# Rows of 7 of 104 edge chunks picked by TensorE from a bf16 split in SBUF, not gathered by DMA

## The chip, the cores and the metric

One core of a Trainium2 chip. The time is the device time of one execution in microseconds (us). Inputs and outputs lie in DRAM (HBM).

## The reference

A graph of 3,125 nodes with 128 features and 53,125 edges sorted by destination. Two residual layers; the first is the one that matters here:

```
h = relu(layernorm(x))
messages = h[src] * edge_weight[:, None]           # 53,125 rows of 128 f32
agg = full(-1e9).at[dst].max(messages)             # maximum per destination
agg = where(agg == -1e9, 0, agg)
x = x + mlp((1 + eps) * h + agg)                   # two 128x128 products, leaky relu
h = relu(layernorm(x))
4 times: h' = gru(segment_sum((h' @ weight[l])[src], dst), h')
out = x + (h' + h)
```

## The kernel before

**Stages.** The kernel normalises the nodes (25 tiles of 128 rows) and stores `h1_dram`, runs over the edges, then runs the MLP by tiles, then four GRU layers in which the segment sum is a dense product: messages (`parts`) times a matrix of edge counts (`counts`, uint8) that the edge stage has filled. TensorE (PE), VectorE (DVE), ScalarE (ACT), GpSimd (POOL) and the DMA queue of SyncE (SP) each have an instruction list written out by hand in order, tied by semaphores. The stages follow one another on each engine.

**The edge stage** (`edges`). The edges are walked by 128 partitions at once, in two halves. A chunk is 512 edges: 4 steps of the walk by 128 partitions. There are 104 chunks, four to a turn (`DEPTH` = 4), 26 turns; `first_turns` = 13. Everything that belongs to a chunk is in a ring of four buffers. For a chunk c:
- POOL (L442 to L452) waits until the maxima of chunk c - 4 are done (`maxed`) and its indices are there (`idx_ready`), then issues 4 indirect DMAs (L450), each fetching 128 rows of 512 bytes from `h1_dram` into `rows`.
- ACT (`step`, L567) makes one-hot matrices of the sources for the counts (L560, L564), waits for the gather, copies the indices of chunk c + 4 (L574), and scales the four sets of rows by the edge weights in place (L577).
- DVE (`turn`, L865) makes one-hot matrices of destinations by comparing an fp16 iota with a value per partition (`hot`, L881, 128x500 into bf16), takes the running maxima along the walk (`maximum`, L894), and adds the counts of both halves v = 0, 1 of the chunk to `counts` (`add_counts`, L904). The maxima form a chain: every one needs that before it. Once a turn it does some steps for one tile of nodes (L843, L849, L857, L862).
- PE (`step`, L631) multiplies the one-hots for the counts, two matmuls of 128x500 for each half v, and once a turn two for `nodes_of_tile` (L647).
- SP (`runs_sp`, L399) stores the maxima of the chunk to `run_dram`.

**Single events.** After turn 12 comes the seam of the halves (`seam_spread_pe`, which waits for the last maxima of the half, and a few operations after it, L660 to L676, L962 to L1008). Behind turn 16 and behind turn 18 PE and ACT turn and multiply the GRU weights (`folds`, L1298 to L1318; `turned` is bank 7, the products go to banks 3 to 6). Turns are run in hardware loops (`Fori`) with a body of one turn.

Of the kernel before, what the change touches and what calls it, by code (L numbers as in the profile page):

```python
# [6 lines left out]
P = 128  # L7
# [15 lines left out]
WIN = 20  # L23
DEPTH = 4
# [38 lines left out]
def gnn_kernel(nc, x, src, dst, edge_weight, w1, b1, w2, b2, eps, weight, w_ih, w_hh, b_ih, b_hh, out):  # L63
# [9 lines left out]
    with ExitStack() as ctx:  # L73
# [26 lines left out]
        parts = sb("parts", [P, pl.tiles, 2, P], F32R)  # L100
        high = sb("high", [P, 2, 4, P], F32)
        shared = sb("shared", [P, 2, 12 * P], F32)
        with ExitStack() as inner:
            second, rows_stored, h2, folds = mlp(nc, pl, w, sems, xT, weight, x, h1_dram, run_dram, x1_dram, h2_dram, fold_dram,
                                          shared, banks, inner, "", edge_sems)
            with ExitStack() as innermost:
                first = edges(nc, pl, w, counts, x, src, dst, edge_weight, w1, b1, w2, b2, eps, weight, w_ih, w_hh,
                              b_ih, b_hh, h1_dram, run_dram, banks, innermost, edge_sems, folds)
            with ExitStack() as innermost:
                third, start = layers(nc, pl, w, sems, counts, xT, parts, high, fold_dram, x1_dram, h2_dram, out,  # L110
                                      rows_stored, shared, banks, innermost, "", None, edge_sems, h2)
            run_together(nc, first, second, start, third)
# [4 lines left out]
        with nc.If(odd > 0):  # L117
            one_by_one = (src, dst, edge_weight)
            clear_semaphores(nc, sems)
            general_maxima(nc, pl, w, counts, one_by_one, h1_dram, run_dram, banks)  # L120
            with ExitStack() as inner:
                second, rows_stored, _, _ = mlp(nc, pl, w, sems, xT, weight, x, h1_dram, run_dram, x1_dram, h2_dram,
                                             fold_dram, shared, banks, inner, "general_")
                run_alone(nc, second)
            with ExitStack() as inner:
                third, _ = layers(nc, pl, w, sems, counts, xT, parts, high, fold_dram, x1_dram, h2_dram, out,
                                  rows_stored, shared, banks, inner, "general_", one_by_one)
                run_alone(nc, third)
# [40 lines left out]
def edges(nc, pl, w, counts, x, src, dst, edge_weight, w1, b1, w2, b2, eps, weight, w_ih, w_hh, b_ih, b_hh,  # L169
          h1_dram, run_dram, banks, ctx, sems, folds):  # L170
# [20 lines left out]
    GX = pl.groups  # L191

# [5 lines left out]

    src_walk = sb("src_walk", [P, RUN], I32)
# [61 lines left out]
    odd_found = sb("odd_found", [P, 5], F32)  # L261
    row_tmp = sb("row_tmp", [P, T], F32)
# [4 lines left out]
    countP, nodeP, termP, weightP = banks[0:2], banks[2], banks[3:5], banks[5:8]  # L267

# [58 lines left out]
    odd_cleared = sem("odd_cleared")  # L327

# [70 lines left out]
    def runs_sp(sp):  # L399
        by_walk = [run_dram[h * (MID + 1):h * (MID + 1) + MID, :].rearrange("(p k) f -> p k f", p=P) for h in range(2)]  # L400

        def step(h, c, u):
            b = u % DEPTH
            sp.wait_ge(maxed, 4 * c + 4)
            k = 4 * c - h * HALF
            to = by_walk[h][:, k:k + 4, :] if isinstance(c, int) else by_walk[h][:, bass.ds(k, 4), :]
            sp.dma_start(to, runs_b[:, b, :, :]).then_inc(stored[b], 16)
        for c in range(DEPTH):
            step(0, c, c)
        for h, a, b in ((0, 1, first_turns), (1, first_turns, turns)):  # L410
            with sp.Fori(a, b) as i:
                for u in range(DEPTH):
                    step(h, DEPTH * i + u, u)
        for b in range(DEPTH):
            sp.wait_ge(stored[b], 16 * turns)
        sp.wait_ge(zero_out, 16)
        sp.wait_ge(small_in, 16 * 9)
        sp.wait_ge(b2_in, 48)

    def edges_pool(pool):  # L420
# [35 lines left out]
        def some_turns(a, b):  # L456
            with pool.Fori(a, b) as i:
                for u in range(DEPTH):
                    step(DEPTH * i + u, u + DEPTH)

        some_turns(1, first_turns + 1)
        for u in range(DEPTH):
            step(DEPTH * (first_turns + 1) + u, u + DEPTH)
            if u == 0:
                seam_rows_pool(pool, 0)
        some_turns(first_turns + 2, first_turns + 3)
        for u in range(DEPTH):
            step(DEPTH * (first_turns + 3) + u, u + DEPTH)
            if u == 0:
                seam_back_pool(pool, 0)  # L470
        some_turns(first_turns + 4, turns)
# [31 lines left out]
    def edges_act(act):  # L503
# [63 lines left out]
        def step(c, u, more):  # L567
            b = u % DEPTH
            hot_sources(c, u)
            act.wait_ge(gathered[b], 16 * (c - b) + 64)  # L570
# [5 lines left out]
            for j in range(4):  # L576
                ins = nc.scalar.activation(rows[:, b, j, :], rows[:, b, j, :], ACT.Copy,  # L577
# [10 lines left out]
        for c in range(DEPTH):  # L588
            step(c, c, True)
        def some_turns(a, b):  # L590
            with act.Fori(a, b) as i:
                weights(i)
                sources(i)
                for u in range(DEPTH):
                    step(DEPTH * i + u, u + DEPTH, True)

        some_turns(1, first_turns + 4)
        folds.turned_act(act)
        some_turns(first_turns + 4, first_turns + 6)
        folds.folded_act(act)  # L600
        some_turns(first_turns + 6, turns - 1)
        weights(turns - 1)
        sources(turns - 1)
        for u in range(DEPTH):
            step(R - DEPTH + u, u + DEPTH, False)

    def edges_pe(pe):
# [23 lines left out]
        def step(c, u):  # L631
            for v in range(2):
# [7 lines left out]
                mm.then_inc(cnt_ready, 1)  # L640

# [11 lines left out]
        def some_turns(a, b):  # L653
            with pe.Fori(a, b) as i:
                for u in range(DEPTH):
                    step(DEPTH * i + u, u + DEPTH)
                    if u == 0:
                        nodes_of_tile(i - 1)
# [19 lines left out]
        some_turns(1, first_turns)  # L678
        pe.wait_ge(terms_out, 3)
        pe.wait_ge(w_done, 4)  # L680
        seam_spread_pe(0)
        some_turns(first_turns, first_turns + 1)
        seam_carry_pe(0)
        some_turns(first_turns + 1, first_turns + 4)
        pe.wait_ge(seam_done, 1)
        folds.turned_pe(pe)
        some_turns(first_turns + 4, first_turns + 6)
        folds.folded_pe(pe)
        some_turns(first_turns + 6, turns)
# [7 lines left out]
    def edges_dve(dve):  # L697
# [167 lines left out]
        def turn(i, first, seam_waits=False):  # L865
# [10 lines left out]
            for u in range(DEPTH):  # L876
# [50 lines left out]
                if not first and u == 1:  # L927
                    count_of_tile(i - 1)

        turn(0, True)  # L930
        with dve.Fori(1, first_turns) as i:
            turn(i, False)
        with dve.Fori(first_turns, first_turns + 1) as i:
            turn(i, False, True)
        seam_chain_dve(dve, 0)
        rows_known_dve(dve, 0)
        with dve.Fori(first_turns + 1, first_turns + 2) as i:
            turn(i, False)
        seam_dve(dve, 0)
        with dve.Fori(first_turns + 2, turns) as i:  # L940
            turn(i, False)
# [71 lines left out]
def mlp(nc, pl, w, sems, xT, weight, x, h1_dram, run_dram, x1_dram, h2_dram, fold_dram, shared, banks, ctx, tag="",  # L1013
# [281 lines left out]
    turned, products = banks[7], [banks[3], banks[4], banks[5], banks[6]]  # L1295
# [287 lines left out]
def layers(nc, pl, w, sems, counts, xT, parts, high, fold_dram, x1_dram, h2_dram, out, rows_stored, shared, banks, ctx, tag="",  # L1583
# [9 lines left out]

    wide = sb("wide", [P, RING, FIVE, W], F32R)
# [501 lines left out]
```

## Time and profile before

| | us |
|---|---|
| median of 3 runs | 1050.18 (1045.24 to 1051.59) |
| the profiled execution | 1047.71, its span 1046.1 |

Over the span PE was busy 66%, DVE 65%, ACT 63% and POOL 42%, at a mean granted clock of TensorE of 0.77. The edge stage takes about the first half of the span; the layers the rest, with hardly any DMA traffic. In the views below times are microseconds from the start of the span unless marked ns. A group's line names the source line, engine, operation, what it writes and reads with shapes, then count, busy time, mean, and the idle time just before it with what ended it. "issue" stands for time in which an engine waited for nothing that the profile shows. In the windows PEclk is the granted clock of TensorE as a share of 2.4 GHz.

### The profile page before, as it was taken

How to read it: one execution, taken by the hardware profiler on the slowest of the kernel's cores; microseconds unless marked ns; L12 is line 12 of the kernel's file. 1: busy time of each engine (PE TensorE's matmuls, PEld its weight loads, DVE VectorE, ACT ScalarE, POOL GpSimd, SP SyncE). 2: the span in 40 equal slices, each digit the busy share in tenths (PEclk: the TensorE clock that was granted, in tenths of full speed). 3: DMA queues.
4: the chain of work that ended last, by engine and by line, in shares of the span. 5: the costliest groups of instructions: out<-in, count | busy, mean ns of one | idle time of the engine just before them, and what ended most of it. 6: DMA issues, size and time to landing. Idle time of an engine off the chain costs nothing.

```text
span 1046.1 us, 13095 instructions
## 1 busy us (share of the span) xinstructions
PE 693.2 (66%) x2499; PEld 420.5 (40%) x2499; DVE 678.1 (65%) x1844; ACT 655.6 (63%) x1479; POOL 442.2 (42%) x464
## 2 busy tenths in 40 slices
PE   1254444445454444554455789999999999999992
PEld 1011111111111111111112578778777877787771
DVE  8787787777778777787776864446444644464424
ACT  5876676666666665766663786656565656565630
POOL 2777777777777777777777400000000000000002
PEclk9975556555555555655555999999999999999996
DMA  6533333333333333333334520000000000000024
GB/s 184 151 111 103 103 102 101 103 108 105 103 101 103 103 101 103 102 104 108 103 102 129 153 62 1 0 1 8 1 1 1 8 0 0 0 8 1 1 61 125
DMA packets 58998, 74.87 MB, mean 72 GB/s; under 512 B 11426, under 2 KB 36736, under 8 KB 58963
## 3 DMA queue, kind: packets, MB, share of 16 engines
q1 hardware_dynamic: 44722, 45.27, 13.6%
q0 software_dynamic: 14240, 29.19, 10.8%
q8 instruction: 15, 0.25, 0.1%
q14 instruction: 21, 0.16, 0.1%
HBM read 39.67 MB, written 34.58 MB: 71 GB/s over the span
## 4 chain that ended last, share of the span: by engine, by line
PE 41%; POOL 25%; issue 18%; DVE 7%; ACT 3%; DMA 3%; POOLq 1%; SPq 1%; DVEq 0%; ACTq 0%
PE bank L1736 26%; POOL rows L450 25%; PE bank L1753 2%; PE bank L1758 2%; PE bank L1754 2%; PE bank L1755 2%; PE bank L1757 2%; PE bank L1756 2%; DMA rows<-h_rows,idx 1%; PE bank L638 1%; DVE xs_run L894 1%; DMA counts<-x_rows 1%; PE bank L1176 1%; ACT rows L577 1%; ACT xs_run L519 1%
## 5 line engine op out<-in xcount | busy, mean ns | idle before, releaser
L450 POOL DMA_INDIRECT rows<-h_rows,idx x416 | 400.9, 964 | 146.2 <-issue 123.1
L638 PE MATMUL bank<-hot_cnt,hot_src 128*128 128x500 bf16 x416 | 202.7, 589 | 289.3 <-DVE hot_cnt L881 271.7
L1736 PE MATMUL bank<-wide,parts 128*128 128x448 f32 x1372 | 288.3, 368 | 0.4 <-ACT parts L1684 0.4
L1736 PEld LDWEIGHTS bank<-wide,parts 128*128 128x128 f32 x1372 | 256.2, 188 | 25.3 <-issue 7.8
L894 DVE SCALAR_TENSOR_TENSOR xs_run<-xs_run,now,rows 128x128 f32<-128x128 f32 x415 | 141.1, 340 | 112.0 <-ACT rows L577 111.7
L1710 ACT CAST wide<-counts 128x1344 fp32r<-128x1344 uint8 x140 | 182.2, 1312 | 44.8 <-PE bank L1736 40.6
L638 PEld LDWEIGHTS bank<-hot_cnt,hot_src 128*128 128x128 bf16 x416 | 27.0, 108 | 454.6 <-DVE hot_cnt L881 208.4
L2043 POOL TENSOR_TENSOR counts<-counts 128x512 f32<-128x512 f32 x5 | 7.1, 1456 | 437.3 <-DMA counts<-x_rows 437.3
L881 DVE TENSOR_SCALAR hot_cnt<-iota_count,now 128x500 bf16<-128x500 f16 x416 | 145.8, 372 | 0.0
L904 DVE TENSOR_TENSOR counts<-bank,counts 128x500 f32 x208 | 140.2, 674 | 6.4 <-PE bank L638 0.2
L1716 DVE CAST wide<-counts 128x896 fp32r<-128x896 uint8 x140 | 85.5, 628 | 79.3 <-PE bank L1736 79.1
L577 ACT ACTIVATE rows<-rows,w_now 128x128 f32<-128x128 f32 x416 | 132.4, 388 | 6.8 <-DMA rows<-h_rows,idx 6.8
L560 ACT ACTIVATE hot_src<-iota_src,src_now 128x128 bf16<-128x128 bf16 x416 | 131.6, 387 | 3.0
L574 ACT COPY idx<-src_walk 128x4 int32 (+1 forms) x100 | 19.2, 192 | 143.1 <-DMA rows<-h_rows,idx 143.1
L1782 DVE SCALAR_TENSOR_TENSOR shared<-bank,bhhc,shared 128x448 f32<-128x448 f32 x28 | 19.1, 683 | 113.8 <-ACT shared L1773 113.8
L564 ACT ACTIVATE hot_src<-hot_src,ones_col 128x512 bf16<-128x512 bf16 x104 | 75.1, 722 | 3.4
L1773 ACT ACTIVATE shared<-bank,bsum 128x448 f32<-128x448 f32 x28 | 17.8, 635 | 69.7 <-PE bank L1758 69.7
L647 PE MATMUL bank<-dst_walk,at_part 128*128 128x209 f32 x100 | 40.0, 555 | 0.0
L647 PEld LDWEIGHTS bank<-dst_walk,at_part 128*128 128x128 f32 x100 | 33.6, 336 | 9.3 <-issue 6.7
L1776 ACT ACTIVATE shared<-shared,bihc 128x448 f32<-128x448 f32 x28 | 18.8, 670 | 24.8 <-DVE shared L1785 24.8
L1788 DVE TENSOR_TENSOR shared<-xT,shared 128x448 f32<-128x448 f32 x28 | 17.5, 626 | 20.6 <-ACT shared L1776 20.6
L1753 PE MATMUL bank<-shared,fold_now 128*128 128x448 f32 x56 | 25.9, 543 | 5.4 <-DVE shared L1785 5.4
(195 smaller groups left out, 646.4 us busy)
## 6 DMA issues: line engine op xcount, KB each, us to landing
run_rows<-xs_run SPq DMA_DIRECT2D x104, 256.0 KB, 2.1
rows<-h_rows,idx POOLq DMA_INDIRECT x416, 2.6
xs_run<-in_x_dram SPq DMA_DIRECT2D x6, 256.0 KB, 5.1
h_rows<-xs_run SPq DMA_DIRECT2D x6, 256.0 KB
shared<-h_rows SPq DMA_DIRECT2D x6, 256.0 KB, 4.3
xr<-in_x_dram SPq DMA_DIRECT2D x6, 256.0 KB, 4.2
x_rows<-xr SPq DMA_DIRECT2D x6, 256.0 KB, 3.6
h_rows<-h SPq DMA_DIRECT2D x6, 256.0 KB, 2.4
```

The costliest lines, as they stand in the source:

```text
L450: pool.indirect_dma_start(out=rows[:, b, j, :], out_offset=None, in_=h1_dram, in_offset=bass.IndirectOffsetOnAxis(ap=idx[:, b, j:j + 1], a ...
L560: ins = nc.scalar.activation(hot_src[:, u % 2, j, :], iota_src[:, :], ACT.Abs, bias=src_now[:, 4 * (u % DEPTH) + j:4 * (u % DEPTH) + j + 1])
L564: nc.scalar.activation(hot_src[:, u % 2, :, :], hot_src[:, u % 2, :, :], ACT.Relu, bias=ones_col[:, 0:1], scale=-1.0).then_inc(src_ready, 1)
L577: ins = nc.scalar.activation(rows[:, b, j, :], rows[:, b, j, :], ACT.Copy, scale=w_now[:, 4 * b + j:4 * b + j + 1])
L638: mm = nc.tensor.matmul(countP[v][:, 0:TW], hot_src[:, u % 2, 2 * v + j, :], hot_cnt[:, 2 * v + j, :], start=(j == 0), stop=(j == 1))
L647: mm = nc.tensor.matmul(nodeP[:, 0:HALF + 1], at_part[:, h, :], dst_walk[:, h, :], start=(h == 0), stop=(h == 1))
L881: ins = nc.vector.tensor_scalar(hot_cnt[:, j, :], iota_count[:, :], now[:, 1, k:k + 1], None, ALU.is_equal)
L894: nc.vector.scalar_tensor_tensor(out=runs_b[:, u, j, :], in0=runs_b[:, pu, pj, :], scalar=now[:, 2, 4 * u + j:4 * u + j + 1], in1=rows[:, ...
L904: nc.vector.tensor_tensor(win, countP[v][:, 0:TW].rearrange("p (t d) -> p t d", d=WIN), win, ALU.add).then_inc(cnt_added, 1)
L1710: nc.scalar.copy(wide[:, slot_of(c, j), 0:3, :], counts[:, FIVE * j:FIVE * j + 3, c * W:(c + 1) * W]).then_inc(act_wide, 1)
L1716: nc.vector.tensor_copy(wide[:, slot_of(c, j), 3:FIVE, :], counts[:, FIVE * j + 3:FIVE * j + FIVE, c * W:(c + 1) * W]).then_inc(dve_wide, 1)
L1736: mm = nc.tensor.matmul(aP[c % 2][:, 0:W], parts[:, t, k, :], wide[:, slot_of(c, j), t % FIVE, :], start=(t == 0 and k == 0), stop=(t == T ...
```

## The change

A lot is three turns, 12 chunks (`LOT` = 3). Turns 4 to 24 are seven lots; turns 0 to 3 and 25 stand alone. In each lot the last chunk (place 2, u = 3) isn't gathered: POOL skips it, and `rows` of it come from PE.
- **Once, in turns 1 to 3** (the loads in turn 0): SP loads the normalised rows back (`h_rest`, which lies in `xT`; 7 DMAs, 1.6 MB), behind the first store. ACT and DVE split them in groups of four tiles into three bf16 parts whose sum is the fp32 value (`split`): two ACT copies and two DVE subtractions of 128x512 for each of the 7 groups, one chunk after another.
- **In each lot**: DVE prepares the chunk's source indices (`few_sources`), PE spreads them to all partitions with 4 small fp32 matmuls (`spread_few`), ACT copies the result to fp16 (`src_wide`). Then DVE makes 25 one-hot matrices of 128x512, one per tile of nodes (`hot_nodes`, a ring of five, `HOTS` = 5), four behind chunk 2 of the lot and three behind each of chunks 3 to 9 (`at_lot`). PE follows one chunk later with 12 matmuls per tile (`pick_rows`: 4 sets of 128 edges by 3 parts, 128 columns each), adding up in bank 7 over all 25 tiles; one tile stands between the two halves of a chunk's counts, the others behind the second. ACT scales the picked rows from PSUM into `rows`.
- `fold_turned` comes behind turn 15, not 16; `turned` moves to bank 3 and the products to banks 4, 5, 6, 3. Loop bodies now hold a lot, except for turns 1 to 3 on PE and POOL; some turns are written out. `parts` is now allocated by `layers`, and `h_parts` (25 KB per partition) by `edges`.

```diff
+LOT = 3
+HOTS = 5
...
+    split_turns = range(1, LOT + 1)
+    lots = [*range(LOT + 1, first_turns, LOT), *range(first_turns, turns - LOT, LOT)]
+    at_lot = {2: range(0, 4), **{k: range(3 * k - 5, 3 * k - 2) for k in range(3, 10)}}
...
+    h_rest = xT.rearrange("p (t f) -> p t f", f=P)
+    h_parts = h_parts_mem[:, 0:3, :, :]
+    hot_node = shared[:, 1, :].bitcast(BF16)[:, 0:HOTS * 512].rearrange("p (s e) -> p s e", s=HOTS)
+    src_wide = small[:, 0:256].bitcast(FP16)
+    pickP = banks[7]
...
+            if c == 0:
+                for g in range(GX):
+                    for n, a, k in x_spans(g):
+                        sp.dma_start(h_rest[0:n, a:a + k, :], h1_dram[P * a:P * a + n * k, :].rearrange(
+                            "(t p) f -> p t f", p=n)).then_inc(h_in_again, 16)
...
+        def turn(i, place, after_first=None):
+            for u in range(DEPTH):
+                if (place, u) == (LOT - 1, DEPTH - 1):
+                    continue
+                step(DEPTH * i + u, u + DEPTH)
...
-        def step(c, u, more):
+        def step(c, u, more, n, place, rounds):
             b = u % DEPTH
+            picked = (place, b) == (LOT - 1, DEPTH - 1)
             hot_sources(c, u)
-            act.wait_ge(gathered[b], 16 * (c - b) + 64)
+            if picked:
+                act.wait_ge(hot_node_used, T * n + T + HOTS)
+                act.wait_ge(maxed, 4 * c + 4 - 4 * DEPTH)
+            else:
+                act.wait_ge(gathered[b], 64 * rounds if b == DEPTH - 1 else 16 * (c - b) + 64)
...
             for j in range(4):
-                ins = nc.scalar.activation(rows[:, b, j, :], rows[:, b, j, :], ACT.Copy,
+                ins = nc.scalar.activation(rows[:, b, j, :], pickP[:, j * P:(j + 1) * P] if picked else rows[:, b, j, :],
+                                           ACT.Copy,
                                            scale=w_now[:, 4 * b + j:4 * b + j + 1])
...
+        def spread_sources(n):
+            act.wait_ge(few_spread, n + 1)
+            nc.scalar.copy(src_wide[:, :], pickP[:, :]).then_inc(wide_ready, 1)
...
+                if (place, u) == (0, 1):
+                    spread_sources(n)
...
-        def step(c, u):
+        def step(c, u, n=0, to_pick=()):
             for v in range(2):
...
                 mm.then_inc(cnt_ready, 1)
+                for t in to_pick[0:1] if v == 0 else to_pick[1:]:
+                    pick_rows(n, t)
+
+        def spread_few(n):
+            pe.wait_ge(few_ready, n + 1)
+            for j in range(4):
+                mm = nc.tensor.matmul(pickP[:, j * P:(j + 1) * P], src_few[:, j:j + 1].broadcast_to([P, P]),
+                                      w["ident"][:, :], start=True, stop=True)
+            mm.then_inc(few_spread, 1)
+
+        def pick_rows(n, t):
+            pe.wait_ge(hot_node_ready, T * n + t + 1)
+            for j in range(4):
+                for k in range(3):
+                    mm = nc.tensor.matmul(pickP[:, j * P:(j + 1) * P], hot_node[:, t % HOTS, j * P:(j + 1) * P],
+                                          h_parts[:, k, t, :], start=(t + j + k == 0),
+                                          stop=(t == T - 1 and j == 3 and k == 2))
+            mm.then_inc(hot_node_used, 1)
...
+        def few_sources(n, c):
+            at_ = src_walk[:, 4 * c:4 * c + 4] if isinstance(c, int) else src_walk[:, bass.ds(4 * c, 4)]
+            nc.vector.tensor_scalar(src_few[:, :], at_, -center, None, ALU.add).then_inc(few_ready, 1)
+
+        def hot_nodes(n, tiles_):
+            for t in tiles_:
+                if t == 0:
+                    dve.wait_ge(wide_ready, n + 1)
+                dve.wait_ge(hot_node_used, T * n + t + 1)
+                nc.vector.tensor_scalar(hot_node[:, t % HOTS, :], src_wide[:, :], node_c[:, t:t + 1], None,
+                                        ALU.is_equal).then_inc(hot_node_ready, 1)
...
+            if k - 3 in range(GX):
+                dve.wait_ge(first_part, k - 2)
+                for n, a, m in x_spans(k - 3):
+                    nc.vector.tensor_tensor(h_rest[0:n, a:a + m, :], h_rest[0:n, a:a + m, :],
+                                            h_parts[0:n, 0, a:a + m, :], ALU.subtract).then_inc(rest_ready, 1)
...
+                if place is not None:
+                    k = DEPTH * place + u
+                    if k == 0:
+                        few_sources(n, c + (LOT * DEPTH - 1))
+                    hot_nodes(n, at_lot.get(k, ()))
...
-    turned, products = banks[7], [banks[3], banks[4], banks[5], banks[6]]
+    turned, products = banks[3], [banks[4], banks[5], banks[6], banks[3]]
```

## Rows read from the trace of the kernel before

**Rows 1.** The page, part 4: the chain that ended last, by engine and by line.
```profile
PE 41%; POOL 25%; issue 18%; DVE 7%; ACT 3%; DMA 3%; POOLq 1%; SPq 1%; DVEq 0%; ACTq 0%
```

**Rows 2.** Waits of POOL, 120 to 547 us: engine, line, released by: us, times, longest.
```profile
POOL rows L450 <- issue: 99.9, 328, 0.3
POOL rows L450 <- DVE xs_run L894: 2.1, 7, 0.3
```

**Rows 3.** Waits of DVE, ACT and PE over the same stretch.
```profile
DVE xs_run L894 <- ACT rows L577: 93.5, 77, 6.5
...
ACT idx L574 <- DMA rows<-h_rows,idx: 120.2, 76, 3.6
...
PE bank L638 <- DVE hot_cnt L881: 212.9, 138, 3.3
```

**Rows 4.** Windows of 61 us, three turns each; columns in the first line.
```profile
core 0: us, PE busy (x) PEld busy (x) DVE busy (x) ACT busy (x) POOL busy (x), PEclk, DMA share, GB/s
120.00:181.00 61.00, 27.79 (x60) 7.15 (x60) 47.10 (x146) 40.88 (x128) 46.37 (x49) 0.54 0.35 104
...
364.00:425.00 61.00, 28.30 (x63) 8.83 (x62) 43.08 (x134) 38.14 (x119) 46.24 (x48) 0.58 0.33 99
...
486.00:547.00 61.00, 27.79 (x62) 7.21 (x62) 47.11 (x145) 40.66 (x126) 46.38 (x49) 0.56 0.35 105
```

**Rows 5.** The same view of a stretch of the layers.
```profile
640.00:700.00 60.00, 60.00 (x261) 48.20 (x261) 26.05 (x44) 37.18 (x39) 0.00 (x0) 1.00 0.00 1
```

**Rows 6.** Lines, 120 to 547 us: count | busy us, mean ns | idle before.
```profile
L450 POOL DMA_INDIRECT rows<-h_rows,idx x336 | 323.4, 962 | 102.4 <-issue 99.9 <-DVE xs_run L894 2.1 <-DMA run_rows<-xs_run 0.3
...
L881 DVE TENSOR_SCALAR hot_cnt<-iota_count,now 128x500 bf16<-128x500 f16 x336 | 117.8, 371 | 0.0
L894 DVE SCALAR_TENSOR_TENSOR xs_run<-xs_run,now,rows 128x128 f32<-128x128 f32 x336 | 114.2, 340 | 93.7 <-ACT rows L577 93.5 <-issue 0.2
L904 DVE TENSOR_TENSOR counts<-bank,counts 128x500 f32 x168 | 113.2, 674 | 4.8
```

**Rows 7.** Timeline, one chunk: start, us, engine, line [idle before].
```profile
300.16 0.68 DVE L881 TENSOR_SCALAR hot_cnt<-iota_count,now 128x500 bf16<-128x500 f16 x2
...
302.03 0.94 POOL L450 DMA_INDIRECT rows<-h_rows,idx  x1 [0.30 <-DMA run_rows<-xs_run]
...
302.32 0.35 DVE L894 SCALAR_TENSOR_TENSOR xs_run<-xs_run,now,rows 128x128 f32<-128x128 f32 x1 [1.48 <-ACT rows L577]
302.58 0.50 DVE L881 TENSOR_SCALAR hot_cnt<-iota_count,now 128x500 bf16<-128x500 f16 x1
...
303.70 0.99 PE L638 MATMUL bank<-hot_cnt,hot_src 128*128 128x500 bf16 x2 [1.77 <-issue]
```

**Rows 8.** Timeline, a pair of that group elsewhere.
```profile
386.61 0.60 DVE L881 TENSOR_SCALAR hot_cnt<-iota_count,now 128x500 bf16<-128x500 f16 x2
```

**Rows 9.** Timeline, first and last of the 416 gathers.
```profile
25.47 1.10 POOL L450 DMA_INDIRECT rows<-h_rows,idx  x1 [19.71 <-DMA h_rows<-xs_run]
...
554.42 1.02 POOL L450 DMA_INDIRECT rows<-h_rows,idx  x1 [0.30 <-issue]
```

**Rows 10.** Timeline, the folded weights on PE and what waits on ACT.
```profile
418.68 4.64 PE L1311 MATMUL bank<-wihT,act 128*128 128x384 f32 x8
...
420.20 0.48 ACT L1317 COPY h<-bank 128x384 f32<-128x384 f32 x1 [3.75 <-PE bank L1311]
...
426.64 1.01 PE L638 MATMUL bank<-hot_cnt,hot_src 128*128 128x500 bf16 x2 [3.32 <-ACT hot_src L564]
```

**Rows 11.** Lines, whole span: shapes near those of the added work.
```profile
L1736 PE MATMUL bank<-wide,parts 128*128 128x448 f32 x1372 | 288.3, 368 | 0.4 <-ACT parts L1684 0.4
...
L1686 ACT CAST parts<-high 128x512 fp32r<-128x512 f32 x24 | 14.9, 619 | 19.6 <-DVE high L1668 19.6
...
L1937 DVE TENSOR_TENSOR parts<-h,high 128x512 fp32r<-128x512 f32 x6 | 4.1, 692 | 0.2
```

**Rows 12.** Timeline: single-tile matrices through PE at 573 us.
```profile
573.18 2.08 PE L1176 MATMUL bank<-w2T,act 128*128 128x128 f32 x8
```

## What the change should do to the time

> **What bounds the kernel now.** I start with the chain that ended last [rows 1]: TensorE (PE) and GpSimd (POOL) lead it. PE's part is the layers behind the edges, which the change leaves alone; POOL's part is the gather line L450, and its "issue" share goes mostly with it. Next the waits of POOL in the steady stretch of the edges [rows 2]: of 102 us idle before its gathers 99.9 are "issue", 0.3 us before each, and only 2.1 us is for the vector engine (DVE). POOL never runs out of permission; it is simply full. The timeline gives the pace [rows 9]: from the first to the last gather 554.42 - 25.47 = 528.95 us for 415 steps, 1.275 us each, 5.10 us a chunk, 61.2 us for a lot of 12 chunks. The other engines wait for it [rows 3]: in 427 us DVE 93.5 us for scaled rows, the scalar engine (ACT) 120.2 us for landings. Windows of one lot's length say the same [rows 4]: DVE 47.1 us busy of 61, ACT 40.7 to 40.9, PE 28 at a mean clock of 0.56. So the edge phase ends when POOL has issued 416 gathers, and a chunk that is not gathered is worth up to 5.10 us.
>
> **What is removed.** Seven chunks, 28 gathers by 1.275 = 35.7 us of POOL. All of it counts only if POOL stays the slowest: a lot then takes 44 x 1.275 = 56.1 us, not 61.2. Each other engine must do 12 chunks and the picking in that time.
>
> **DVE.** Its work in a lot now is 61.2 less its idle time, 93.5 / 427 x 61.2 = 13.4, so 47.8 us. Added are 25 comparisons (`hot_nodes`) of 128x512 fp16 into bf16, the operation of L881 with 12 columns more. A pair of those takes 0.60 us [rows 8] or 0.68 [rows 7], so 0.30 to 0.34 each in a row; the mean reported is 0.371 [rows 6], and one that fell on a running gather took 0.50 [rows 7]. Bounds: 25 x 0.30 = 7.5 and 25 x 0.50 = 12.5; since the new ones stand three in a row I take 0.33, 8.2 us. `few_sources` is one small operation, at most the 0.34 of an L894 [rows 6]. Sum 47.8 + 8.2 + 0.3 = 56.3 us: POOL and DVE come out level, at 56.1 and 56.3 (55.6 to 60.6 by the bounds). The plan spreads the comparisons, three a chunk over eight chunks and four once, so no chunk grows by more than 1.3 us.
>
> **PE.** Added per lot: 300 matmuls of 128 columns, each with a load of its own, and 4 small ones to spread the indices. No row shows a bf16 matmul of 128 columns. Below: L638 runs two of 500 columns in 0.99 us at the low clock [rows 7], so 128 columns 0.127. Above: L1176, fp32, has 8 records in 2.08 us, 0.26 each [rows 12]. I take 0.13, as both are single passes of bf16, and loads hide there behind matmuls: 39 us a lot at the low clock. Today's 28 us at 0.56 are 28 x 0.56 / 0.5 = 31 at the low clock (1.2 GHz), together 70 us at 1.2 GHz and 35 at 2.4. It fits into 56.1 us from a mean clock of 0.5 x 70 / 56.1 = 0.63 on. The clock follows the work: 0.54 to 0.58 where PE is 46% busy [rows 4], 1.00 where it is busy throughout [rows 5]. A PE that falls behind at 1.2 GHz is busy throughout and so earns the high level; I expect about 0.7 to 0.8 and no bound here, but matmuls of counts that sometimes come late to DVE, since a tile's twelve stand between the two halves of a chunk.
>
> **ACT.** One copy of 128x512 from PSUM per lot (0.62 as in L1686 [rows 11]), and the four scalings of the picked chunk read PSUM; against some 17 us of waiting per lot (120.2 x 61.2 / 427 [rows 3]) that is nothing. It loses one wait for a landing and gains two for PE. The wait in `spread_sources` holds back the next `hot_sources`, hence PE and DVE, by what DVE is late by then; I expect a microsecond or two, inside the slack of the ring.
>
> **The ring.** A gather waits for the maxima of four chunks before. How much room that leaves now is seen at the folded weights: ACT stands 3.75 us and more for L1311 and the next counts start late [rows 10], DVE waits up to 6.5 us for scaled rows [rows 3], yet POOL never waits over 0.3 us for DVE [rows 2]. So at least 6.5 us of delay are covered. After the change POOL skips a slot at the picked chunk and asks for its buffers 5.1 us sooner: of the cover only 1.4 us is sure, and what covered it was DVE's 13.4 us of idle time, which is gone. So delays now cost: the folded weights 0 to 5.1 us (I take 3), the seam between the halves, another such stop, 0 to 5.1 (2), late matmuls and the held comparisons 0 to 1.5 us per lot (0.5, so 3.5 in all).
>
> **Ahead of the lots.** Turns 1 to 3 split the rows: 14 DVE subtractions (0.69 each as L1937 [rows 11], 9.7 us, with a memset about 10.3) into 13.4 us of idle time, 14 ACT copies by 0.62 = 8.7 us into 17. SP issues seven more loads, 1.6 MB, in front of the second store, which the gathers' landings share the DMA engines with. Cost 0 to 5, taken 1.5. Loads, split and the memset thus cost little, but without that cover would cost some 20 us. The exchange of banks for the folded products costs nothing: same matmuls, same copies.
>
> **Sum.** 35.7 - 3 - 2 - 3.5 - 1.5 = 25.7 us. The profiled execution took 1047.7 (span 1046.1), so 1022.0 by its own measure; the median of the runs shown, 1050.2, lies 2.5 above it. I forecast 1022 us, between the profiled execution's and the 1024.5 from the median.
>
> **Rivals.** (a) DVE is the bound. Comparisons at 0.371 to 0.50 make a lot 57.4 to 60.6 us: 3.8 down to 0.6 us saved per lot, 27 down to 4, less the same stops: 1025 to 1048. For it: DVE and POOL are level in the sum. Against: nothing between three comparisons in a row. Chance 0.2.
> (b) Slower: PE stays at 1.2 GHz. Then a lot takes its 70 us, 8.8 us more than now; seven times that is 62 us: about 1110. It decides from a mean clock under 0.5 x 70 / 61.2 = 0.57, which is today's 0.56. Against it stands only that a saturated PE has 1.00 in rows 5; that the picks come in bursts with gaps between speaks for it in part. At clocks between 0.57 and 0.63 it gives 0 to 5 us per lot. Chance 0.08, and half of it slower.
> (c) Slower: comparisons hold up POOL. If each kept a gather's issue waiting for its 0.371 us, POOL's lot would be 56.1 + 25 x 0.371 = 65.4 us, 4.2 over today's 61.2, together 29 us: about 1077. It decides from 5.1 / 25 = 0.20 us per comparison. Against it: four such comparisons a chunk run beside the gathers today, the gather at 302.03 still took 0.94 us, below the mean of 0.962 [rows 6], and it was the comparison that stretched to 0.50 [rows 7]. The Trainium skill, page "SBUF — State Buffer", section "Who interferes with whom", says that a `tensor_scalar` in a mode that uses the ports shared with GpSimd keeps it from writing descriptors for its whole length; by that rule (c) would hold. Here the row shows the vector engine being held and not POOL. Chance 0.04.
> (d) The change does less than it says: the three-turn loops cost as much at their ends, or the delays use up all 35.7 us. Time within 1% of before, 1040 to 1060. Chance 0.06.
> The forecast keeps 0.62.
>
> **How the numbers follow.** A measurement of this kernel can tell about 1% (10.5 us) from no change. Faster by more than that: the forecast, nearly all of (a), a quarter of (b): 0.84. Within 1%: the rest of (a), part of (b) and (d): 0.09. Slower: (b), (c) and a little of (d): 0.07. Range: all stops free and POOL alone gives 1047.7 - 35.7 = 1012; stops at their upper bounds (5.1 + 5.1 + 10.5 + 5) leave 10 us, 1038. With 2 us for the spread of the runs below, 1010 to 1038.
>
> **What would show it.** Right: 388 gathers of about 1.27 us, POOL's waits on DVE grown from 2.1 to some 10 us and placed at turns 13 and 19; DVE idle for rows down from 93.5 to below 20; PE's clock at 0.65 or more between 90 and 520 us; last gather near 528. Wrong: gathers much longer than 0.96 (c); PE busy over 90% with the clock at 0.5 and DVE waiting for L638's counts (b); comparisons over 0.4 us in the mean and POOL waiting all along (a); the layers behind the edges should keep their length, or the sum is not about this change.

## The result, and the profile after

| | before | after |
|---|---|---|
| median, same chip (us) | 1049.09 (1045.24 to 1051.59) | 1058.97 (1057.65 to 1061.29) |
| the profiled execution's span | 1046.1 | 1055.9 |

The ratio is 1.0096, interval [1.0072, 1.012]: 10 us slower, where 1022 had been forecast, so 37 us are to be explained. Two places hold them. The edge stage gains nothing at all, and the layers behind it, which the change was to leave alone, are 6.5 us longer.

The changed kernel, all records of the gather (line L482, before L450): count, duration min/median/max in ns, first and last start; then why POOL sat idle.

```profile
L482 POOL DMA_INDIRECT rows<-h_rows,idx x388: 941/947/1278, 24.8 to 555.5; - x194
...
  DVE xs_run L1032: 49.1, 62
```

The gathers are as fast as before and 28 fewer, yet the last one starts at 555.5 us, against 554.42 in [rows 9] and the 528 of the forecast. POOL now waits 49.1 us for the running maxima (L1032, before L894). Its waits, those of DVE and those of ACT over the stretch of [rows 2] and [rows 3]:

```profile
POOL rows L482 <- issue: 83.9, 252, 5.1
POOL rows L482 <- DVE xs_run L1032: 45.4, 50, 4.7
...
DVE xs_run L1032 <- ACT rows L622: 20.4, 18, 4.3
DVE counts L1042 <- PE bank L712: 15.2, 19, 1.4
DVE now L1010 <- issue: 12.0, 5, 4.3
DVE xs_run L1032 <- issue: 3.1, 11, 0.5
DVE at_part L957 <- issue: 2.2, 2, 1.2
DVE ge L951 <- issue: 2.0, 1, 2.0
...
ACT hot_src L600 <- PE bank L712: 61.0, 42, 3.5
ACT high L639 <- PE bank L722: 33.3, 7, 8.9
```

POOL's wait for DVE is 45.4 us, where 2.1 stood. So POOL, which had been the slowest, now waits for DVE, and DVE's own 93.5 us of waiting for rows [rows 3] are down to 20.4. But it also stands 19.3 us (12.0 + 3.1 + 2.2 + 2.0) for "issue", for nothing that the profile shows, up to 4.3 us at a time; before, the largest sum of that kind was 0.2 us. The timeline of DVE shows where:

```profile
242.64 0.39 DVE L1010 COPY now<-terms 128x48 f32 x1 [4.04 <-issue]
242.80 0.42 DVE L951 TENSOR_SCALAR ge<-iota_src,prevn 128x128 bf16<-128x128 bf16 x2
243.13 0.60 DVE L1019 TENSOR_SCALAR hot_cnt<-iota_count,now 128x500 bf16<-128x500 f16 x2
244.76 0.61 DVE L957 SCALAR_TENSOR_TENSOR at_part<-iota_src,lastn,ge 128x128 f32<-128x128 bf16 x2 [1.03 <-issue]
245.83 0.35 DVE L1032 SCALAR_TENSOR_TENSOR xs_run<-xs_run,now,rows 128x128 f32<-128x128 f32 x1 [0.45 <-issue]
```

L1010 is the first instruction of a turn, and this turn begins the third pass of the first loop over lots. DVE's two loops over lots have three and two passes, so three jumps back, and before L1010 there are three long stands: 4.28 us at 177.72, this one, and 3.19 us at 489.15. Shorter stands follow each, in the first instructions behind the jump. POOL's waits for DVE lie behind them: 1.2 us in the window 120 to 181, then 8.7 in 181 to 242 and 11.3 in 242 to 303, where the forecast had expected them at turns 13 and 19.

Lines over the same stretch, as [rows 6] before (the comparisons that the change adds are L984, its matmuls L731):

```profile
L482 POOL DMA_INDIRECT rows<-h_rows,idx x307 | 294.6, 960 | 130.8 <-issue 83.9 <-DVE xs_run L1032 45.4 <-ACT idx L619 1.5
L731 PE MATMUL bank<-h_parts,shared 128*128 128x128 bf16 x2100 | 149.4, 231 | 0.0
...
L1019 DVE TENSOR_SCALAR hot_cnt<-iota_count,now 128x500 bf16<-128x500 f16 x328 | 120.9, 389 | 0.0
...
L984 DVE TENSOR_SCALAR shared<-high 128x512 bf16<-128x512 f16 x175 | 54.8, 367 | 0.0
```

54.8 us of comparisons are 7.8 a lot, where 8.2 had been taken. Windows, for [rows 4]:

```profile
120.00:181.00 61.00, 35.52 (x356) 24.40 (x355) 50.59 (x159) 40.94 (x127) 46.36 (x49) 0.84 0.34 101
181.00:242.00 61.00, 38.24 (x366) 27.52 (x366) 52.45 (x163) 39.87 (x125) 41.70 (x44) 0.84 0.32 99
...
364.00:425.00 61.00, 41.78 (x376) 29.47 (x376) 53.94 (x171) 41.33 (x129) 44.55 (x47) 0.85 0.35 103
```

PE earned the higher clock, 0.84 where 0.54 stood, and is free for 19 us or more of 61; DVE is busy 51 to 57, 53.0 in the mean of the seven windows. The layers' matmuls, which nothing in the diff touches (L1888, before L1736), in the view of one line, the kernel before and then the one after:

```profile
L1736 PE MATMUL bank<-wide,parts x1372: 360/363/716, 588.8 to 1012.2; 128*128 128x448 f32 x196
```

```profile
L1888 PE MATMUL bank<-wide,parts x1372: 358/368/714, 592.9 to 1022.8; 128*128 128x448 f32 x196
```

The median matmul takes 368 ns for 363, and from the first to the last pass 429.9 us for 423.4. The clock is 1.00 in both. Of the two tiles that this matmul reads the diff moved one in SBUF: `layers` now allocates `parts` later, at byte 152608 of a partition, not 115424. `wide` stayed at 178208. (`high`, `shared` and the tile stage's buffers moved down to fill the gap.)

### The profile page after: what moved, and what is told of

Its sections match the earlier page's. It is cut to its first block, busy times and chain, and to the rows that moved or that the text cites. A ratio compares the mean times of both kernels' runs of the same rounds, so it can differ in the third digit from the quotient of the medians.

```text
span 1055.9 us, 17170 instructions
## 1 busy us (share of the span) xinstructions
PE 777.5 (74%) x4655; PEld 563.3 (53%) x4655; DVE 734.5 (70%) x2042; ACT 662.1 (63%) x1500; POOL 414.9 (39%) x436
## 4 chain that ended last, share of the span: by engine, by line
PE 53%; DVE 17%; issue 12%; ACT 7%; DVEq 3%; POOL 3%; DMA 3%; SPq 1%; POOLq 0%; ACTq 0%
PE bank L1888 26%; PE bank L712 6%; PE bank L731 5%; DVE xs_run L1032 4%; DVE hot_cnt L1019 4%; POOL rows L482 2%; ACT hot_src L600 2%; PE bank L1905 2%; PE bank L1910 2%; PE bank L1908 2%; PE bank L1907 2%; PE bank L1906 2%; PE bank L1909 2%; ACT rows L622 2%; DVEq L942 2%
## 5 line engine op out<-in xcount | busy, mean ns | idle before, releaser
L482 POOL DMA_INDIRECT rows<-h_rows,idx x388 | 374.0, 964 | 174.2 <-issue 104.6
L712 PE MATMUL bank<-hot_cnt,hot_src 128*128 128x500 bf16 x416 | 157.3, 471 | 218.2 <-DVE hot_cnt L1019 180.0
L1888 PE MATMUL bank<-wide,parts 128*128 128x448 f32 x1372 | 294.9, 373 | 0.4 <-ACT parts L1836 0.4
L1888 PEld LDWEIGHTS bank<-wide,parts 128*128 128x128 f32 x1372 | 256.6, 188 | 31.2 <-issue 7.6
L712 PEld LDWEIGHTS bank<-hot_cnt,hot_src 128*128 128x128 bf16 x416 | 29.4, 105 | 295.1 <-issue 188.3
L1032 DVE SCALAR_TENSOR_TENSOR xs_run<-xs_run,now,rows 128x128 f32<-128x128 f32 x415 | 141.1, 340 | 31.7 <-ACT rows L622 28.5
L731 PEld LDWEIGHTS bank<-h_parts,shared 128*128 128x128 bf16 x2100 | 140.8, 105 | 31.0 <-issue 9.5
L1042 DVE TENSOR_TENSOR counts<-bank,counts 128x500 f32 x208 | 140.3, 674 | 18.2 <-PE bank L712 15.4
L1019 DVE TENSOR_SCALAR hot_cnt<-iota_count,now 128x500 bf16<-128x500 f16 x416 | 151.6, 385 | 0.0
L731 PE MATMUL bank<-h_parts,shared 128*128 128x128 bf16 x2100 | 149.4, 231 | 0.0
L622 ACT ACTIVATE rows<-rows,w_now 128x128 f32<-128x128 f32 x388 | 123.4, 388 | 0.0
L984 DVE TENSOR_SCALAR shared<-high 128x512 bf16<-128x512 f16 x175 | 54.8, 367 | 0.0
L619 ACT COPY idx<-src_walk 128x4 int32 (+1 forms) x100 | 18.2, 182 | 57.6 <-DMA rows<-h_rows,idx 31.0
```

The source lines that it names most:

```text
L482: pool.indirect_dma_start(out=rows[:, b, j, :], out_offset=None, in_=h1_dram, in_offset=bass.IndirectOffsetOnAxis(ap=idx[:, b, j:j + 1], a ...
L622: ins = nc.scalar.activation(rows[:, b, j, :], pickP[:, j * P:(j + 1) * P] if picked else rows[:, b, j, :], ACT.Copy, scale=w_now[:, 4 * b ...
L712: mm = nc.tensor.matmul(countP[v][:, 0:TW], hot_src[:, u % 2, 2 * v + j, :], hot_cnt[:, 2 * v + j, :], start=(j == 0), stop=(j == 1))
L731: mm = nc.tensor.matmul(pickP[:, j * P:(j + 1) * P], hot_node[:, t % HOTS, j * P:(j + 1) * P], h_parts[:, k, t, :], start=(t + j + k == 0) ...
L1019: ins = nc.vector.tensor_scalar(hot_cnt[:, j, :], iota_count[:, :], now[:, 1, k:k + 1], None, ALU.is_equal)
L1032: nc.vector.scalar_tensor_tensor(out=runs_b[:, u, j, :], in0=runs_b[:, pu, pj, :], scalar=now[:, 2, 4 * u + j:4 * u + j + 1], in1=rows[:, ...
```

## The experiments

Theory: the vector engine's loop bodies of three turns cost a stand at each jump, the moved `parts` slows the layers, and what is left of the miss is late counts and rows. Rivals: the picking as such (more work, more waits) makes DVE or POOL late; the layers are slower for what the edge stage leaves behind.

**The placement alone.** The kernel before with `parts` allocated as in the changed one:

```diff
-        parts = sb("parts", [P, pl.tiles, 2, P], F32R)
...
+    sb("h_parts", [P, 4, T, P], BF16)
...
+    parts = None if one_by_one else sb("parts", [P, T, 2, P], F32R)
```

> The kernel before with one thing of the change: the weights of the layers' big product (parts) are allocated where the change puts them, 37 KB higher; nothing else moves but high, shared and the tile stage's buffers, as in the change. Theory 'place': the matmuls of the layers start 5 ns further apart there (200.5 to 205.7 ns), so the time grows by about 7 us (ratio 1.006 to 1.007) and the edge stage keeps its length. Rival 'it comes from elsewhere' (code, the engines' instruction loads): the same time as before, matmuls 200 to 201 ns apart.

Measured: 1056.52 us, ratio 1.0064 [1.0047, 1.0081]. The edge stage kept its length (last gather at 553.6 us), the layers' matmuls did not:

```profile
L1737 PE MATMUL bank<-wide,parts x1372: 358/368/722, 590.1 to 1020.5; 128*128 128x448 f32 x196
```

430.4 us. Nothing is picked here, so the moved addresses do it alone, `parts` or what moved with it.

**The placement undone.** The changed kernel with `parts` back at its old place and `h_parts` laid over it:

```diff
-    h_parts_mem = sb("h_parts", [P, 4, T, P], BF16)
+    h_parts_mem = nc.alloc_sbuf_tensor_at("h_parts", [P, 4, T, P], BF16, offset=115424)
```

> The changed kernel with parts at its old address, and the bf16 split laid over it. Theory 'place': 6 to 7 us faster than the changed kernel, about 1052, all of it in the layers, edge stage unchanged (last counts at 566 us). Rival: no gain.

Measured: 1050.4 us, ratio to the kernel before 1.0017 [0.9994, 1.0041]; median matmul 363 ns, layers 423.3 us. The last gather stays late, at 554.0 us. So the layers' part of the miss is explained, and 28 gathers fewer still buy nothing.

**The loops on DVE written out.**

```diff
-        with dve.Fori(0, lots_first) as n:
+        for n in range(0, lots_first):
...
-        with dve.Fori(lots_first + 2, len(lots)) as n:
+        for n in range(lots_first + 2, len(lots)):
```

> The changed kernel with the vector engine's seven lots written out, no loops over lots on that engine. Theory 'code loading': the engine stands about 4 us, and 1.5 us more just behind it, at each of the three jumps back; written out the stands go and the edge stage ends 10 to 15 us earlier (about 1045 to 1049 us). Rival 'it would have stood anyway, for late rows and counts': under 4 us gained.

Measured: 1037.54 us, ratio 0.9899 [0.9868, 0.9931]: faster than the kernel before, and 21.4 us below the changed kernel, where 10 to 15 had been expected. The last gather starts at 531.8 us. Of DVE's stands for "issue" 0.3 us are left, and POOL's waiting for DVE falls from 45.7 to 20.7 us (both from 112 to 550 us):

```profile
DVE xs_run L1032 <- ACT rows L622: 25.0, 21, 4.5
POOL rows L482 <- DVE xs_run L1032: 20.7, 47, 2.7
ACT high L639 <- PE bank L722: 13.9, 6, 2.8
DVE counts L1042 <- PE bank L712: 12.3, 15, 1.2
```

DVE's waits for rows and counts are about what they were (22.5 and 15.2 us over the same stretch of the changed kernel). So what was gained is the stands themselves, 19.3 us, and what came late behind them, as ACT's 33.3 us for L722, now 13.9.

**Both together.**

> The changed kernel with both mends: the vector engine's lots written out, and parts at its old address. Theory 'two separate causes': the gains add, 1037.5 - 7 = about 1030 to 1031 us, a ratio of 0.983 to the kernel before. Rival 'they overlap': no better than vector_unrolled, 1037.

Measured: 1032.22 us, ratio 0.9839 [0.9819, 0.9858], 27 us below the changed kernel: the two gains add. Windows of its edge stage:

```profile
181.00:242.00 61.00, 41.09 (x375) 29.07 (x374) 54.79 (x173) 42.12 (x131) 46.38 (x48) 0.82 0.35 104
242.00:303.00 61.00, 39.09 (x379) 28.04 (x379) 56.02 (x182) 44.57 (x140) 45.13 (x47) 0.88 0.35 107
```

Over the seven windows from 120 us DVE is now busy 53 to 57 of 61 us, 55.2 in the mean.

**A loop without picking.** Is it the jump, the length of the body, or the picking? The kernel before with DVE's single-turn loops (about 100 vector instructions a body) written as bodies of three turns (the text on record counts some 306 instructions in one):

```diff
-        with dve.Fori(1, first_turns) as i:
-            turn(i, False)
+        with dve.Fori(0, (first_turns - 1) // 3) as n:
+            for place in range(3):
+                turn(3 * n + (1 + place), False)
```

> The kernel before with loop bodies of three turns on the vector engine, as in the changed kernel, and nothing picked. Theory 'a body over some size is loaded anew at each jump': if the size is passed here, the vector engine stands 4 us at each of its jumps, and the kernel takes the same time as before, since 13 us of idle time a lot and 6.5 us of cover in the ring lie over it. Rival: no stand at the jumps, so it needs the longer body with the comparisons. Either way 1049 us, within 2.

Measured: 1049.56 us, ratio 1.0005 [0.9995, 1.0015]. The longest "issue" of DVE is 0.2 us: no stand at any jump. Counted in the programs as built, with register and semaphore instructions, a body of three turns holds some 345 instructions (more than the 306 on record) and one of the changed kernel some 397. So the next kernel has bodies of six turns (turns 1 to 12; the text on record says 18) and of five (behind the seam), by the same count some 687 and 573 instructions:

> The kernel before, nothing picked and no parts; only the vector engine's loops over single turns are written as loops of six turns (turns 1 to 18) and of five turns (behind the seam), some 600 vector instructions a body where three turns were some 306. Theory: a stand at a loop's jump comes from the number of instructions between two jumps. Then the vector engine stands about 4 us, for nothing that the profile shows, at every jump, and the first waits behind it stretch as in the changed kernel, some 6 us in a turn in all. The time stays within 0.5% of 1049, since the 13 us of idle time in a lot and the ring of buffers cover one such stand: the last gather stays at 554 us. Rival: the stands come with the picking (its waits, its addresses) and not with the length of the body; then the engine never stands over 0.5 us at a jump, as in the loop of three turns.

Measured: 1049.28 us, ratio 0.9999 [0.9985, 1.0013], last gather at 555.6 us. DVE over 112 to 550 us:

```profile
DVE xs_run L894 <- ACT rows L577: 87.9, 74, 6.0
DVE now L872 <- issue: 5.9, 2, 3.1
...
DVE counts L904 <- issue: 1.1, 3, 0.4
DVE xs_run L894 <- issue: 0.9, 2, 0.6
```

Two loops of two passes each have two jumps back, and there are two stands of some 3 us at the first instruction of a turn, 3.95 a jump with what follows ((5.9 + 1.1 + 0.9) / 2), where up to 6 had been expected. Nothing is picked and no tile has moved, so the longer body does it. The point lies somewhere between 345 and 397 instructions, as far as the length alone decides; where a body begins in the code was not varied. And it costs nothing here: DVE waits 87.9 us for rows, against 95.4 over the same stretch of the kernel before, so the 7.9 us of stands come out of idle time. In the changed kernel that idle time has been spent, and the same stand goes to the end.

**How much is the picking itself?** The changed kernel with one of PE's 12 matmuls for a tile; the picked rows therefore lack 11 of 12 products:

```diff
-            for j in range(4):
-                for k in range(3):
-                    mm = nc.tensor.matmul(pickP[:, j * P:(j + 1) * P], ...
+            j, k = t % 4, 0
+            mm = nc.tensor.matmul(pickP[:, j * P:(j + 1) * P], ...
```

> The changed kernel with one matmul of the twelve per tile: the picked rows are wrong (11 of 12 products are left out), every comparison, wait and signal stays. Theory 'TensorE's picks come late': the vector engine's waits for counts (15 us) and for scaled rows (22 us) mostly go, the edge stage ends 15 to 25 us earlier. Rival 'the vector engine alone is the bound': its 54 us of busy time a lot and the jumps back stay, 5 us or less gained.

Measured: 1049.38 us, ratio 0.9995 [0.998, 1.001], 9.6 us below the changed kernel; last gather at 544.6 us. The placement stays bad (368 ns) and the stands stay (11.2 us before `now`). DVE's wait for counts falls:

```profile
DVE now L1008 <- issue: 11.2, 3, 4.3
DVE counts L1040 <- PE bank L712: 3.6, 5, 1.2
```

In the changed kernel PE is busy 39 of 61 us in the mean, so it isn't the bound, but eleven of its twelve matmuls still cost 10 us. That is the net of two things, as with less to do PE had a lower clock here, 0.53 to 0.64 in the windows for 0.81 to 0.85, at which the matmuls of the counts take longer. That it is their place between counts which costs the time is so far only a theory.

**Other place for the picks.** If it is the tile between the two halves of a chunk's counts, move it behind both (from the version with both repairs):

```diff
-                for t in to_pick[0:1] if v == 0 else to_pick[1:]:
+                for t in () if v == 0 else to_pick:
```

> As unrolled_and_back, and no tile's matmuls between the two halves of a chunk's counts: all of a chunk's tiles stand behind the second half. Theory 'a tile between the halves makes the second half late': the waits of the vector engine for counts (12 to 13 us, about 1 us in the fourth chunk of every lot) shrink to under 6, 3 to 7 us faster than unrolled_and_back. Rival 'the gathers already set the pace of a lot, 56.1 us of 57': under 3 us.

Measured: 1039.71 us, ratio 0.9912 [0.9889, 0.9935], 7 us more than with the tile in between. The wait for counts did shrink, and was overtaken:

```profile
DVE xs_run L1033 <- ACT rows L623: 30.7, 20, 6.1
POOL rows L483 <- DVE xs_run L1033: 27.5, 50, 5.2
...
DVE shared L985 <- PE bank L732: 7.2, 14, 0.9
DVE counts L1043 <- PE bank L713: 6.1, 11, 1.4
```

It fell from 12.8 to 6.1 us, but a new one of 7.2 us stands before the comparisons, which find no free slot in the ring of five, since PE frees them later; waiting for rows grew from 26.5 to 30.7. The wait was moved, not removed, and that the place in between is what costs isn't shown: the other place costs more.

**How much is DVE's work?** The changed kernel with comparisons of 2 columns instead of 512 (and one more memset, once, in turn 1); the picked rows are then wrong:

```diff
-                nc.vector.tensor_scalar(hot_node[:, t % HOTS, :], src_wide[:, :], ...
+                nc.vector.tensor_scalar(hot_node[:, t % HOTS, 0:2], src_wide[:, 0:2], ...
```

> The changed kernel with comparisons of 2 columns in place of 512: the picked rows are wrong (they come from one-hots of zeros), all else stays. The comparison then takes some 0.1 us for 0.37. Theory 'vector time counts': up to 25 x 0.25 = 6 us a lot less work, edge stage 15 to 30 us shorter. Rival 'TensorE and the jumps set the pace': under 12 us (the matmuls stay).

Measured: 1039.7 us, ratio 0.9915 [0.9895, 0.9935], last gather at 536.8 us, 19.3 us below the changed kernel with the stands still there (12.6 us before `now`). The comparison of 2 columns still has a mean of 251 ns against 367, 31.1 us for 175 of them against 54.8:

```profile
L984 DVE TENSOR_SCALAR shared<-high 128x2 bf16<-128x2 f16 x175 | 31.1, 251 | 1.0 <-PE bank L731 1.0
```

These are 23.7 us less of DVE's work, and the older comparisons `hot_cnt` come down with them, from 389 to 370 ns in the mean, 6 us more for the 336 of seven lots. Together some 30 us less work bring 19.3 us of time, and POOL's wait for DVE falls from 45.7 to 18.3 us (112 to 550 us). So DVE's work is the bound for most of the stage: about two thirds of what is taken from it becomes time.

**The loops of PE and ACT written out too,** from the version with both repairs:

> unrolled_and_back with the turns of TensorE and of the scalar engine written out as well, none left in a loop. If the loops of these two engines cost as the vector engine's did, the late counts and the late rows in the first turn of a looped lot go away, and the time falls from 1032 us to some 1024 to 1028, near the forecast of 1022. Rival: their jumps are hidden, since both have idle time at every turn; then 1031 to 1034 us, no difference that can be told.

Measured: 1030.94 us, ratio 0.9832 [0.9807, 0.9856], last gather at 533.5 us, against 1032.22 and 535.1. The intervals overlap: the rival holds, these engines' jumps are hidden.

**What about the address?** Two layouts of the kernel with the moved `parts`, with one run each, so that the matmuls in the trace say more than the total. The first puts 704 unused bytes ahead of `parts` (now at 153312, `wide` at 178912); the second exchanges the two tiles (`wide` at 152608, `parts` at 197408).

> before_parts_moved with 704 bytes left empty ahead of the parts, so that the packed weights of the layers stand at the same address modulo 1024 bytes as in the kernel before, but still behind the parts. Theory of alignment: the pitch of the layers' matmuls goes back from 205 ns to 200 ns and the layers from 430 to 423.5 us, about 1049 us in all. Rival, the region of the partition or the neighbour counts: the pitch stays at 205 ns, the layers at 430 us, about 1056 us.

> before_parts_moved with the two tiles exchanged: the weights that stood at byte 178208 of a partition now stand at 152608, and the parts at 197408, where nothing else follows. If it is the place of the parts that decides, being ahead of the weights or between them and what they are multiplied with, the pitch goes back to 200 ns and the layers to 423.5 us, about 1049 us. If it is any departure from the addresses of the kernel before, the pitch stays at 205 ns and the time at about 1056 us.

Measured: 1053.15 and 1058.14 us. The matmuls of the first:

```profile
L1738 PE MATMUL bank<-wide,parts x1372: 358/365/714, 590.8 to 1017.3; 128*128 128x448 f32 x196
```

and of the second:

```profile
L1737 PE MATMUL bank<-wide,parts x1372: 360/368/722, 592.0 to 1022.5; 128*128 128x448 f32 x196
```

The padding brings half of it back (426.5 us of layers, median 365), which neither theory had expected: the place of `parts` modulo 1024 bytes, which is here that of the kernel before, doesn't decide alone, and neither does the region. But `wide` moved by 704 bytes too, and the two aren't separated. Exchanging the tiles brings nothing; as both addresses changed with it, it rules out only that the order is all that matters. Why a matmul takes 363, 365 or 368 ns by where its operands lie stays open.

## Why the prediction was wrong

- **Removed, 35.7 us of POOL:** right in size, 388 gathers of 960 ns in the mean and 1.27 apart where nothing holds them. It never became time, since POOL waited 45.4 us for DVE, where some 10 had been expected.
- **DVE, 47.8 + 8.2 + 0.3 = 56.3 a lot:** 8.2 measured 7.8. The older comparisons grew from 371 to 389 ns, which no term held: 48 a lot, so 0.9 us a lot. With both repairs DVE is busy 53 to 57 of 61 us, level with POOL as forecast. Two engines that are level make every stop of DVE count, and that is where the step failed: the sum held no term for the **longer loop bodies**. They stood only in rival (d), "the three-turn loops cost as much at their ends", at a chance of 0.06, without a row or a price. The three jumps cost DVE up to 19.3 us of standing, and writing the loops out gives back 21.4 us (or 18.2, from 1050.4 to 1032.22), most of the 25.7 that the change was to gain.
- **PE, 39 us a lot added at the low clock, clock 0.7 to 0.8:** it is 0.84, and rival (b), which waited for a clock under 0.57, is out. At the high level twelve matmuls of a tile take 0.83 us, 0.07 each, which fits the 0.13 assumed at the low one. PE is not the bound; what it delays is the next term. The timeline of the changed kernel's PE:

```profile
227.01 0.83 PE L731 MATMUL bank<-h_parts,shared 128*128 128x128 bf16 x12
227.68 0.59 PE L712 MATMUL bank<-hot_cnt,hot_src 128*128 128x500 bf16 x2
```

- **Late matmuls, 3.5 us of 10 allowed for all stops:** mis-sized. DVE waits 15.2 us for counts, and with 11 of 12 matmuls left out the time falls by 9.6 us. That is 6 more than the term, measured with the stands still there; with both repairs it wasn't measured, and moving the picks gained nothing.
- **The ring, "at least 6.5 us of delay are covered" before and 1.4 after:** the mechanism was right: a stand of 3 us at a jump is free in the loop of six turns, while those of 3 to 4 us in the changed kernel cost time.
- **"The layers behind the edges should keep their length":** failed. Moving `parts` was read in the diff and costed at nothing; with nothing else changed it costs 6.7 us (0.64% of 1049), and the layers grow by 7.0 (430.4 less 423.4).
- **Rival (c), comparisons hold up POOL through a shared port:** out. 175 more of them leave the gather at 960 ns (962 in [rows 6]). One of them took up to 568 ns (the view of their line: count, min/median/max in ns), as one of the older ones did in the kernel before, 570. The Trainium skill, page "SBUF — State Buffer", section "Who interferes with whom", says that with a DVE instruction in a 2-port mode whoever issues first gets the shared ports and the other is blocked fully. So that rule gives (c) only where DVE comes first. The trace doesn't show which mode the comparisons are in; the gather's mean shows no blocking of POOL.

```profile
L984 DVE TENSOR_SCALAR shared<-high x175: 332/343/568, 128.3 to 541.6; 128x512 bf16<-128x512 f16 x175
```

- **Rival (a), DVE is the bound:** right on who is the bound, but by another way: it priced the comparisons at 0.371 to 0.50 us, and they took 0.367. Its sum is off as well. 27 to 4 us saved, less the 10 us of the same stops, are 1031 to 1054 from 1047.7, not 1025 to 1048; the measured 1058.97 lies outside both.

Together: of the 37 us the loops are 18 to 21 and the address about 7. The 10 left, 1032.22 against 1022, stay open. 7 of them lie in the edge stage (last gather at 535.1 us, forecast 528) and 3 behind it (from the last gather to the end of the span 494.7 us, 491.7 in the kernel before). Over the stretch of [rows 2] POOL there still waits 20.9 us for DVE, where the forecast had some 10. Late counts (6 us over their term in the changed kernel) and the slower older comparisons (5 to 6 us in seven lots) are candidates; no run separates them.

## What to carry to other kernels

When a change spends an engine's idle time, list first what that idle time used to hide: stops that cost nothing before become time. Two edits that look like packing are part of that list, how many instructions a loop body holds and where a tile is allocated; both can be tried alone in the kernel before. There the first shows itself only as a stand and not as time, so look for the stand in the trace. A wait is worth an experiment only if what is queued behind it is known: moving the picks behind both halves took away 6.7 us of waiting and brought 7 us of time.

## What the runs showed of the hardware

- A jump back in a loop of the vector engine costs nothing visible at some 345 instructions a body, 3 to 4 us at 397, 573 and 687, at the first instruction of the next pass. The packets of an instruction queue in the page's part 3 grow with the longer bodies. Single-turn loops have 21 of them, and with bodies of three turns and then of six turns the page has:

```profile
q14 instruction: 24, 0.20, 0.1%
```

```profile
q14 instruction: 42, 0.34, 0.1%
```

The changed kernel has 54, and its version with DVE's loops written out, which has no such stand, 39. This fits instructions that are brought in again at a jump, but the count alone doesn't show it. The Trainium skill, page "Runtime: NRT & Kernel Launch", section "Instruction fetch mechanics", says that a taken branch whose target has left the two pages of 256 instructions kept on chip waits for a transfer of its page. The trace agrees in kind (a stand of 4.04 us at a jump back), and puts the point between 345 and 397 instructions (registers and semaphores counted), under the 512 that the two pages hold.
- The same fp32 matmul of 128x448 at a granted clock of 1.00 took a median of 363, 365 or 368 ns where only the allocation of tiles in SBUF differed.
- A comparison of 2 columns takes 251 ns in the mean and one of 512 takes 367; as records of neighbours overlap, busy time is the better measure, 31.1 us for 175 against 54.8. By either, more than half of the 25 comparisons' price isn't in their columns.
